# First cross attention: score products over a head's own 24 rows, one copy of the query slots, and turns for the batches that exist

## What was changed

The buffers QT0 and QT1 lose their dimension of four: each is one copy of the flipped slots over all 128 partitions. The products select the head's rows on both operands (24 for `scores`, 25 with the maximum for `scores_t`) and take them as a group of rows. VectorE makes one copy for QT0 (four before) and one for QT1 (two before, and two on ScalarE). The two memsets of these buffers go. The last two batches' turns stand outside the loop: neither prepares a further batch, and the last makes no plain scores and maxima. Within a turn, every sixth of the steps between which VectorE takes a maximum now has none, so that more of the maxima come after the last step. Constants that counted the two batches past the end are lowered by two (or four) in all later stages; those lines are left out here.

```diff
-        QT0 = sb("l0_QT0", [P, 4, H0 // 4, SQ], F16, at=l0)
-        QT1 = sb("l0_QT1", [P, 4, H0 // 4, SQ], F16, at=l0)
+        QT0 = sb("l0_QT0", [P, H0 // 4, SQ], F16, at=l0)
+        QT1 = sb("l0_QT1", [P, H0 // 4, SQ], F16, at=l0)
...
-        def slots_with_maxima(r, copy):
-
-            at = slice(SLOT * r, SLOT * r + NEGMAX + 1)
-            return copy(QT1[at, r], bk(2).bitcast(F16)[at].rearrange("p (g q) -> p g q", q=SQ))
...
-            pool.memset(QT0[:], 0.0).then_inc(S["l0_init"], 1)
             tokens(2)
-            pool.memset(QT1[:], 0.0).then_inc(S["l0_init"], 1)
             context(1, 2)
             setup2_gpsimd(pool)
-            with pool.Fori(0, B // 2) as i:
+            with pool.Fori(0, B // 2 - 1) as i:
                 for u in range(2):
                     b = 2 * i + u
                     tokens(b + 3)
                     pool.wait_ge(S["l0_ST"], b * H0 + 1)
                     values(b + 2, 1 - u)
-                    context((b + 2) % B, b + 3)
+                    context(b + 2, b + 3)
+            pool.wait_ge(S["l0_ST"], (B - 2) * H0 + 1)
+            values(B, 1)
 
...
             def queries(turn):
 
                 dve.wait_ge(S["l0_slotT"], turn)
-                for r in range(4):
-                    at = slice(SLOT * r, SLOT * r + NEGMAX)
-                    dve.tensor_copy(QT0[at, r], bk(7).bitcast(F16)[at].rearrange("p (g q) -> p g q", q=SQ)).then_inc(S["l0_QT0"], 1)
+                dve.tensor_copy(QT0[:], bk(7).bitcast(F16).rearrange("p (g q) -> p g q", q=SQ)).then_inc(S["l0_QT0"], 1)
...
             def with_maxima(turn):
 
                 dve.wait_ge(S["l0_maxT"], turn)
-                for r in range(2, 4):
-                    ins = slots_with_maxima(r, lambda to, at: dve.tensor_copy(to, at))
-                ins.then_inc(S["l0_QT1b"], 1)
+                dve.tensor_copy(QT1[:], bk(2).bitcast(F16).rearrange("p (g q) -> p g q", q=SQ)).then_inc(S["l0_QT1"], 1)
...
-            def turn(own, b, u, first=False):
-                tiles = iter(range(NS0))
+            def turn(own, b, u, first=False, prepare=True, score=True):
+                todo = iter(range(NS0) if score else ())
+                calls = itertools.count()
 
                 def some(n):
-                    maxima(b + 2, 1 - u, [next(tiles) for _ in range(n)])
-
-                tokens(own, (b + 2) % B, b + 3)
+                    for k in itertools.islice(todo, n):
+                        maximum(b + 2, 1 - u, k)
+
+                if prepare:
+                    tokens(own, b + 2, b + 3)
                 some(MAX_DIVIDE)
                 if not first:
                     divide(own, b - 1)
                 some(MAX_ADD - MAX_DIVIDE)
                 if not first:
                     add(b - 1)
-                operands(own, b + 3, u, lambda: some(1))
-                maxima(b + 2, 1 - u, tiles)
-                with_maxima(b + 2)
-                queries(b + 3)
+                if prepare:
+                    operands(own, b + 3, u, lambda: some(1 if next(calls) % 6 != 5 else 0))
+                some(NS0)
+                if score:
+                    with_maxima(b + 2)
+                if prepare:
+                    queries(b + 3)
...
-            dve.wait_ge(S["l0_init"], 7)
...
-            maxima(1, 0, range(NS0))
-            dve.wait_ge(S["l0_init"], 8)
+            for n in range(NS0):
+                maximum(1, 0, n)
             with_maxima(1)
...
-            with dve.Fori(1, B // 2) as i:
+            with dve.Fori(1, B // 2 - 1) as i:
                 own.at(i)
                 for u in range(2):
                     turn(own, 2 * i + u, u)
             own.end()
-            own = Tally(S["dve"], 1, L0_OWN - 1)
+            own = Tally(S["dve"], 3, L0_OWN - 3)
             own.at(0)
+            turn(own, B - 2, 0, prepare=False)
+            turn(own, B - 1, 1, prepare=False, score=False)
...
-            def with_maxima(turn):
-
-                act.wait_ge(S["l0_maxT"], turn)
-                for r in range(2):
-                    slots_with_maxima(r, lambda to, at: act.activation(to, at, ACT.Copy)).then_inc(S["l0_QT1"], 1)
-
...
-            def turn(b, u, first=False):
+            def turn(b, u, first=False, prepare=True, score=True):
                 for h in range(H0):
                     act.wait_ge(S["l0_ST"], b * H0 + h + 1)
...
-                    if h == AT_CONTEXT:
+                    if prepare and h == AT_CONTEXT:
                         context(b + 3)
...
-                with_maxima(b + 2)
-                keys(b + 3, u)
+                if prepare:
+                    keys(b + 3, u)
...
-            act.wait_ge(S["l0_init"], 8)
-            with_maxima(1)
...
-            with act.Fori(1, B // 2) as i:
+            with act.Fori(1, B // 2 - 1) as i:
                 for u in range(2):
                     turn(2 * i + u, u)
+            turn(B - 2, 0, prepare=False)
+            turn(B - 1, 1, prepare=False, score=False)
...
                 for n in tiles:
                     h, j = n // QT, n % QT
+                    r = slice(SLOT * (h % 4), SLOT * (h % 4) + NEGMAX)
                     if n == 0:
                         pe.wait_ge(S["l0_KTT"], turn)
-                    if n < 8:
-                        pe.wait_ge(S["l0_QT0"], 4 * (turn - 1) + h + 1)
+                        pe.wait_ge(S["l0_QT0"], turn)
                     if n >= 2:
                         pe.wait_ge(S["l0_max"], (turn - 1) * NS0 + n - 1)
-                    pe.matmul(bk(4 + n % 2), QT0[:, h % 4, h // 4, j * P:(j + 1) * P], KTT[:, u, h // 4, :],
+                    pe.matmul(bk(4 + n % 2), QT0[r, h // 4, j * P:(j + 1) * P], KTT[r, u, h // 4, :],
                               start=True, stop=True).then_inc(S["l0_S"], 1)
...
             def scores_t(b, u, h):
 
-                if h < 2:
-                    pe.wait_ge(S["l0_QT1"], 2 * b + h + 1)
-                if h == 1:
-                    pe.wait_ge(S["l0_QT1b"], b + 1)
+                r = slice(SLOT * (h % 4), SLOT * (h % 4) + NEGMAX + 1)
+                if h == 0:
+                    pe.wait_ge(S["l0_QT1"], b + 1)
                 if h >= 2:
                     pe.wait_ge(S["l0_P"], b * H0 + h - 1)
                 for t in range(KT):
                     ins = pe.matmul(psum[:, 2 * (h % 2) + t // 2, (t % 2) * SQ:(t % 2 + 1) * SQ],
-                                    KTT[:, u, h // 4, t * P:(t + 1) * P], QT1[:, h % 4, h // 4, :],
+                                    KTT[r, u, h // 4, t * P:(t + 1) * P], QT1[r, h // 4, :],
                                     start=True, stop=True)
                 ins.then_inc(S["l0_ST"], 1)
...
-            def turn(b, u, first=False):
+            def turn(b, u, first=False, prepare=True, score=True):
                 for h in range(H0):
                     scores_t(b, u, h)
-                    scores(b + 2, 1 - u, [2 * h])
+                    if score:
+                        scores(b + 2, 1 - u, [2 * h])
...
-                    if h == AT_CONTEXT:
-                        pe.wait_ge(S["l0_QT0"], 4 * b + 8)
+                    if prepare and h == AT_CONTEXT:
+                        pe.wait_ge(S["l0_QT0"], b + 2)
                         flip_context(b + 3)
...
-                    scores(b + 2, 1 - u, [2 * h + 1])
-
-                pe.wait_ge(S["l0_max"], (b + 2) * NS0)
+                    if score:
+                        scores(b + 2, 1 - u, [2 * h + 1])
+
                 pe.wait_ge(S["l0_P"], b * H0 + H0)
-                flip_q(2, 1 - u).then_inc(S["l0_maxT"], 1)
-                flip_slots(b + 3, u)
+                if score:
+                    pe.wait_ge(S["l0_max"], (b + 2) * NS0)
+                    flip_q(2, 1 - u).then_inc(S["l0_maxT"], 1)
+                if prepare:
+                    flip_slots(b + 3, u)
                 values(b, u, NG - 1)
...
-            with pe.Fori(1, B // 2) as i:
+            with pe.Fori(1, B // 2 - 1) as i:
                 for u in range(2):
                     turn(2 * i + u, u)
+            turn(B - 2, 0, prepare=False)
+            turn(B - 1, 1, prepare=False, score=False)
...
-            pe.wait_ge(S["l0_KTT"], B + 2)
-            pe.wait_ge(S["l0_QT0"], 4 * (B + 2))
-            pe.wait_ge(S["l0_QT1"], 2 * (B + 1))
-            pe.wait_ge(S["l0_QT1b"], B + 1)
```

More of the change, by code:

```diff
@@ L1 @@
+import itertools
 from contextlib import ExitStack
@@ L413, in build @@
         STEPS0 = 19
-        L0_OWN = 2 * STEPS0 + B * (STEPS0 + 1)
+        L0_OWN = 2 * STEPS0 + (B - 2) * (STEPS0 + 1) + 2
         MAX_DIVIDE, MAX_ADD = 4, 10
         H_SELECT, H_FLIP, H_PROJECT = 0, 2, 4
-        def slots_with_maxima(r, copy):
-            at = slice(SLOT * r, SLOT * r + NEGMAX + 1)
-            return copy(QT1[at, r], bk(2).bitcast(F16)[at].rearrange("p (g q) -> p g q", q=SQ))
         def l0_gpsimd(pool):
@@ L514, in operands, with maximum @@
```

(82 more changed lines are left out.)

## What the kernel has to compute

```python
q = hidden_states @ Wq
k = encoder_hidden_states @ Wk
v = encoder_hidden_states @ Wv
...
q = _layernorm(q, gq, bq)
k = _layernorm(k, gk, bk)
scale = 1.0 / np.sqrt(hd).astype(np.float32)
scores = jnp.einsum('bhqd,bhkd->bhqk', q, k) * scale
attn = jax.nn.softmax(scores, axis=-1)
out = jnp.einsum('bhqk,bhkd->bhqd', attn, v)
out = out.transpose(0, 2, 1, 3).reshape(B, Sq, D)
return out @ Wo
```

## The kernel as it stood

| | before |
|---|---|
| median of 3 runs | 1723.88 us (1717.75 to 1732.74) |
| the profiled execution's own time | 1725.3 us |
| its span | 1723.5 us |
| busy: TensorE, its weight loads, VectorE, ScalarE, GpSimd | 77%, 50%, 77%, 37%, 13% of the span |
| first product of `scores_t` | at 93.4 us |
| last projection of the first cross attention | ends at 425.1 us |

### One profiled run, no edit

The page is one execution under the profiler, slowest core; times in us unless marked ns, Lnnn a source line. Parts: engine busy times, 40 slices in busy tenths (PEclk is TensorE's granted clock), DMA queues, the critical chain, the costliest instruction groups (busy, mean ns, idle before and its releaser), DMA issues.

```text
span 1723.5 us, 24906 instructions
## 1 busy us (share of the span) xinstructions
PE 1330.5 (77%) x8064; PEld 857.6 (50%) x8064; DVE 1326.4 (77%) x2727; ACT 646.2 (37%) x1071; POOL 230.4 (13%) x243
## 2 busy tenths in 40 slices
PE   2577888787436369999999569999989999976670
PEld 1244545444225234444444327677667677664560
DVE  6888888887878769999989788767857867854547
ACT  1156665654223233333333214433433433423440
POOL 3600000000012100000000121021111111201530
PEclk9689999998557669999999679999999999988895
DMA  6000000000000000000000000000000000000200
GB/s 185 1 1 1 2 1 0 0 0 0 0 0 0 9 10 18 20 21 18 23 18 14 1 0 1 2 0 0 0 1 1 1 0 0 0 1 0 74 24 24
DMA packets 24527, 20.42 MB, mean 12 GB/s; under 512 B 3054, under 2 KB 20763, under 8 KB 24475
## 3 DMA queue, kind: packets, MB, share of 16 engines
q1 hardware_dynamic: 24474, 19.74, 3.8%
HBM read 18.65 MB, written 1.05 MB: 11 GB/s over the span
## 4 chain that ended last, share of the span: by engine, by line
PE 55%; DVE 21%; issue 15%; ACT 5%; POOL 2%; DVEq 0%; SPq 0%; DMA 0%; POOLq 0%; ACTq 0%
PE psum L1852 10%; PE psum L1420 6%; PE psum L1403 3%; PE psum L1405 3%; PE psum L1404 3%; DVE l_QA L520 3%; PE psum L1797 2%; PE psum L1833 2%; PE psum L1834 2%; PE psum L1786 2%; PE psum L1810 2%; PE psum L1787 2%; PE psum L1408 2%; POOL rstd L377 2%; DVE st L362 1%
## 5 line engine op out<-in xcount | busy, mean ns | idle before, releaser
L377 POOL TENSOR_TENSOR rstd<-ve,mhalf 128x2 f32<-128x2 f32 (+3 forms) x58 | 55.6, 959 | 1409.9 <-DVE ve L368 1409.9
L520 DVE TENSOR_REDUCE l_QA<-psum 128x1 f16<-128x512 f32 x288 | 190.7, 687 | 35.8 <-PE psum L753 35.5
L1740 ACT ACTIVATE l_PT<-psum 128x512 f32<-128x512 f32 x192 | 112.0, 596 | 189.5 <-PE psum L1834 188.4
L1852 PEld LDWEIGHTS psum<-l_V,l_PT 128*128 128x128 f32 x1536 | 176.5, 192 | 7.8 <-issue 3.8
L1852 PE MATMUL psum<-l_V,l_PT 128*128 128x65 f32 x1536 | 177.7, 273 | 0.0
L636 ACT ACTIVATE l_PT<-psum 128x1024 f32<-128x1024 f32 x128 | 131.6, 1028 | 91.5 <-PE psum L811 90.9
L753 PE MATMUL psum<-l_KT,l_QT 128*128 128x512 f16 x288 | 113.9, 398 | 56.5 <-DVE l_QA L520 49.9
L1455 ACT ACTIVATE e_fg<-psum,eb1T 128x512 f32<-128x512 f32 x128 | 88.0, 687 | 171.1 <-PE psum L1405 171.1
L1637 DVE TENSOR_REDUCE l_nm<-psum 128x1 f32<-128x768 f32 x144 | 130.2, 950 | 26.8 <-PE psum L1811 24.5
L1420 PE MATMUL psum<-e_a,e_wT 128*128 128x512 f32 x258 | 131.6, 591 | 0.0
L1484 DVE TENSOR_SCALAR e_l<-psum,eb1T 128x512 f32<-128x512 f32 x128 | 96.1, 751 | 27.7 <-PE psum L1405 26.0
(11 more groups left out here) (398 smaller groups left out, 2640.1 us busy)
## 6 DMA issues: line engine op xcount, KB each, us to landing
e_wn<-in_L_ffn_w SPq DMA_DIRECT2D x33, 128.0 KB, 2.0
l_m<-in_mask_Bx1xSxS_if SPq DMA_DIRECT2D x8, 512.0 KB, 3.3
e_wn<-in_L_ffn_w SPq DMA_DIRECT2D x33, 64.0 KB, 1.8
padb<-in_mask_BxS_ik SPq DMA_DIRECT2D x1, 1024.0 KB
out<-X SPq DMA_DIRECT2D x2, 512.0 KB, 3.2
X<-in_x SPq DMA_DIRECT2D x1, 896.0 KB, 11.3
Wkv<-in_L_xattn_Wkv SPq DMA_DIRECT2D x1, 512.0 KB
CT<-in_ctx SPq DMA_DIRECT2D x1, 256.0 KB, 2.8
```

The lines of the kernel that those rows point to most:

```text
L520: dve.tensor_reduce(QA[:, u, n % QT, n // QT, NEGMAX:NEGMAX + 1], bk(4 + n % 2), AX.X, ALU.max, negate=True).then_inc(S["l0_max"], 1)
L1740: act.activation(PT2[:, h % 2, 2 * k:2 * k + 2, :], bk(n % 2).rearrange("p (k q) -> p k q", q=SQ), ACT.Exp).then_inc(S["l2_P"], 1)
L1852: ins = pe.matmul(bk(2 + c % 2)[:, at:at + HD2 + 1], PT2[:, h % 2, t, j * P:(j + 1) * P], V2[:, u, t, h, :], start=(t == 0), stop=(t == KB ...
```

## Expected

VectorE's maxima were taken to pace the first cross attention. Savings of 12.6 (copies), 13.8 (turn 7), 18.8 (turn 8) and 2 us (start) sum to 47 us, giving 1677 us, range 1660 to 1697 us.

## On the chip

Run time went up by 3.2%.

| | before | changed |
|---|---|---|
| median | 1723.47 us (4 runs, 1717.75 to 1732.74) | 1779.16 us (4 runs, 1777.47 to 1784.30) |
| ratio, 95% interval | | 1.032 (1.027 to 1.037) |
| span of the profiled execution | 1723.5 us | 1782.5 us |
| mean granted TensorE clock over the span (1.00 is 2.4 GHz) | 0.887 | 0.824 |
| end of the first cross attention (last addition to X) | 426.0 us | 482.9 us |

The account below looks back on a forecast made before the run.

Parts of the forecast that it names:

- The products over 24 rows stream as many columns as before, so I count nothing for them.: First cross attention's score products: taking 24 rows leaves the streamed columns unchanged, so nothing was counted for them.
- The named way to the slower side: Score products over row groups stop overlapping: four take 1.10 us, not 0.61; 63 us more, kernel 1740 us.
- Shorter copies: Turn's end: one VectorE copy each for QT1 and QT0, 2.1 us saved in six full turns, 12.6 us.
- 2 us at the start for copies and clears: Start of the first cross attention: two cleared buffers and shorter copies give perhaps 2 us.
- Work for absent batches: Last two turns: turn 7 prepares nothing, 13.8 us less; turn 8 has neither preparation nor maxima, 18.8 us less.
- turn 7: Seventh of eight turns: without preparation it should take 27 us of 40.8, 13.8 us less.
- turn 8: Last turn: without preparation or maxima, exponentials set it, some 22 us, 18.8 us less.
- VectorE paces it: First cross attention's turns of 40.8 us: VectorE's maxima take 21.2 us a turn and TensorE's score products wait for them.

## Looking back

### Why the prediction was wrong

The main cause of the slowdown: score products over 24 and 25 rows, in place of 128, let the granted clock of TensorE fall from 0.98 to 0.62 in the full turns, where most of the work then ran at 1.2 GHz. A full turn went from 40.5 to 51.2 us. With this slice alone put into the kernel before, the kernel took 1810.0 us; with the changed kernel's products taken over all 128 rows and nothing else of its schedule changed, 1693.6 us, and the stage ended 88 us earlier.

By the steps of the prediction:

- "The products over 24 rows stream as many columns as before, so I count nothing for them." This step failed. Each product is indeed as quick at a given clock (four transposed ones 0.61 us in either kernel), but the term was 0 and measured +85 us: the ratio 1.0323 of the changed kernel less the 0.9828 of the same kernel with products over all rows, of 1723 us. The prediction read durations of single products and never asked what sets the clock that they run at, though the profile gives it for every slice. The loss reached untouched products too: the values of four heads took 3.17 us, not 1.93.
- The named way to the slower side (the four products of a head no longer overlap, take 1.10 us and cost 63 us) had the wrong mechanism. They took 1.03 us at the lower clock, which comes near 1.10 by chance, and 0.61 us at the upper, overlapped as before; and it left out the values, the flips and the preparation, which slow down with the same clock.
- Shorter copies, 12.6 us, and 2 us at the start for copies and clears, 14.6 us together. One copy over 128 rows did take 0.69 us, as assumed. With products over all 128 rows, the kernel with one copy took 1693.6 us and the one with the old copies and clears 1710.1 us: 16.5 us. That the total comes close is luck, for both parts are off. At the start 7.9 us were gained, not 2: the first keys' copy of the turns began at 85.27 and not 93.19 us, without two clears of 3.51 us each on GpSimd and with one query copy of 0.69 us in place of four that took 2.84 us. In the six full turns 4.5 us were gained, not 12.6 (42.0 to 41.2 us).
- The place of the maxima: not counted, measured +11 us to the end of the stage (409.2 against 397.8 us with the maxima in their old places), +14 us between the medians and +18 us by the ratios (0.9925 and 0.9819). With seven of 32 maxima after the last step of the preparation, not five, a full turn took 42.0 and not 40.4 us. Turns in which the clock never dipped took 41.0 to 41.2 against 40.1 us; the rest came in turns in which it fell after TensorE had waited for VectorE. Why it fell in some of them and not in others is not shown.
- Work for absent batches, 13.8 + 18.8 = 32.6 us: with this part alone the stage ended at 397.8 us, not 426.0, 28 us earlier, and the kernel took 1695.7 us, 31 us below the kernel before that ran beside it. The last two turns with their tail took 62.6 us (335.23 to 397.8) and not 88.9 (337.07 to 426.0), 26 us less where 32.6 were forecast. Right in its cause, and 6 us too high, most of it in turn 7: from its first exponential to that of turn 8 it took 31.1 us (40.5 before), not 27; turn 8 up to the last addition took 29.4 us (46.4 before), 17.0 less where 18.8 were forecast.
- "VectorE paces it": the trace before agrees; in the changed kernel the products do. VectorE waited 114.5 us for the plain products (35.5 before), and its busy time in 300 us of turns is 184.8 us, against 233.5 in 277.

The sum with the terms as measured: -31 for the absent work, +11 to +18 for the maxima, -16.5 for copies and clears, +85 for the rows, or +49 to +56 us; measured +55.7 us. The kernels form one chain from the one before to the changed one, so these steps must add up to about the whole, and the sum is no further proof of any of them.

On the clock's two levels: the Trainium skill, "TensorE: Matmul & The Clock Gate", section "Part 1: The HAM clock gate", says that the array's clock has two levels and that recent busy-ness of the array chooses between them. The two levels agree with this trace (0.60 and 0.38 us for the same product). Busy-ness read as the time in which TensorE has an instruction does not: it was busy for 262.4 of 300 us (87%) in the changed turns at 0.62, and for 224.2 of 277 us (81%) at 0.98 before. The measurement decides: with the same order of instructions the granted clock was 0.62 with products over 24 and 25 rows, 0.82 over 64 and 0.93 over 128. The same page, in the row on small-K matmuls of its section "Why this matters for your kernels", says that a single product over 32 rows takes the time of one over 128 and that the gain is in running several tiles at once. The first half agrees with the trace at the same clock (0.61 us for four at either width). No run here shows the second, as the four products of a head, which follow one another, share one group of rows.

What stays open: whether the number of rows matters as such or the number of cells of the array in use was not separated, as the columns of the stationary operand of the score products stayed at 128 in every run. Nor was the number of rows separated from the change of group: at 24 rows the products move between four groups from head to head, at 64 between two, at 128 not at all, and 24 rows of always the same group were not tried. How much added wide work would have brought the clock back fully was not tried either.

### What to carry to other kernels

Slicing a padded product down to its useful rows saved no time by itself here (0.61 us for four products at either width), and it can bring down the clock for everything that TensorE does around it, here from 0.98 to 0.62; look at the granted clock of the stage and not only at durations. If the narrow form is needed for something else (here one copy in place of four), measure each alone: absent work removed, with wide products and maxima as they were, is 31 us here, and it was hidden under an 85 us loss. In a loop in which TensorE waits for VectorE, the place of VectorE's work counts as well: two of 32 maxima moved to the end of a turn cost 1.6 us a turn here, part of it in turns in which the clock fell.

### What the runs showed of the hardware that was not expected

- Granted clock against rows of the score products, with copies, waits, order and columns the same: 0.62 (24, 25 rows), 0.82 (64), 0.93 (128).
- Rows in which one operand is zero kept the clock up: before, 104 (or 103) of 128 rows of the query operand were zeros, at a clock of 0.98; with the same zeros left out of the products it was 0.66.
- TensorE busy for 4.00 of 4.00 us ran at 0.50 (358 to 366 us of the changed kernel). It reads as busy because each product takes longer; a full engine in the profile is no sign of a fast one.
